# V projected in 128-token pieces, the head parities placed by VectorE's eviction

## What was changed

A V matmul takes 128 tokens as its stationary operand and all 128 channels of `Wv` as the moving one; a half takes 4 of them in place of 16. In PSUM the partitions are now the tokens of two chunks and the columns are all heads. The eviction is four operations of 64 partitions and 256 elements in place of two of 512: for each chunk `c` and each parity `e` it reads the 64 partitions of that chunk and writes the 64 partitions of that parity, which for `c != e` are the other half.

```diff
-                        o = Vz[rows, n, 8 * j:8 * j + 8, :, c, :]
-                        s = src[rows, :].rearrange("p (n h d) -> p n h d", n=8, d=D)
-                        bias = bv[rows, :].rearrange("p (h e d) -> p e h d", e=2, d=D)[:, c, None].to_broadcast([CH, 8, HP, D])
-                        ins = nc.vector.tensor_tensor(o, s, bias, ALU.add)
+                        for e in range(2):
+                            o = Vz[CH * e:CH * e + CH, n].rearrange("p (t c) h e d -> p c e t h d", c=2)[:, c, e, 4 * j:4 * j + 4]
+                            s = src[rows, :].rearrange("p (t h e d) -> p e t h d", h=HP, e=2, d=D)[:, e]
+                            bias = bv[rows, :].rearrange("p (h e d) -> p e h d", e=2, d=D)[:, e, None].to_broadcast([CH, 4, HP, D])
+                            ins = nc.vector.tensor_tensor(o, s, bias, ALU.add)
...
-                    for t in range(8):
-                        c0 = HALF * int(name[1]) + CH * t
-                        for e in range(2):
-                            ins = pe.matmul(dst[CH * e:CH * e + CH, CH * t:CH * t + CH], G[:, c0:c0 + CH],
-                                            WQKV[:, 2, :].rearrange("p (h e d) -> p e h d", e=2, d=D)[:, e], start=True, stop=True)
+                    for t in range(4):
+                        c0 = HALF * int(name[1]) + C * t
+                        ins = pe.matmul(dst[:, C * t:C * t + C], G[:, c0:c0 + C], WQKV[:, 2, :], start=True, stop=True)
```

## The computation

```python
N, C, T = 16, 128, 1024          # 8 heads of 16 channels, 16 chunks of 64 tokens
vh = (v.transpose(0, 2, 1) @ Wv.T + bv).reshape(N, nc, 64, 8, 16)
...
out = einsum('bnhqk,bnkhd->bnqhd', attn, vh)
```

## Baseline

| what | before |
|---|---|
| time, median of 3 | 495.49 us (494.56 to 497.06) |
| the profiled execution: time, span | 495.97 us, 494.2 us |
| granted TensorE clock, share of full | 0.983 |
| TensorE matmul busy | 439.2 us (89%) |
| VectorE busy | 344.0 us (70%) |
| ScalarE busy | 242.4 us (49%) |
| GpSimd busy | 271.8 us (55%) |
| V matmuls (line 808) | 1024 records, 36.9 us busy |
| V evictions (line 644) | 64 operations, 43.5 us busy, 680 ns each |

### One profiled run, no edit

How to read it: one execution, slowest core, us unless ns; L and a number is a source line. 1 busy time by engine, 2 the same in 40 slices (tenths; PEclk the granted TensorE clock), 3 DMA queues, 4 the chain that set the end, 5 groups by cost and what they waited for, 6 DMA issues and landing times.

```text
span 494.2 us, 19935 instructions
## 1 busy us (share of the span) xinstructions
PE 439.2 (89%) x8538; PEld 334.3 (68%) x8602; DVE 344.0 (70%) x637; ACT 242.4 (49%) x578; POOL 271.8 (55%) x261
## 2 busy tenths in 40 slices
PE   3779998999999999999999998999999899999881
PEld 0557777777767677777767776776777777677550
DVE  6524757686776768687676868767686876778665
ACT  1417464454736445562735456373546636364430
POOL 9033553657375465737555574745557564654651
PEclk9979999999999999999999999999999999999996
DMA  8464434544454454445445453644545364434122
GB/s 258 138 149 140 105 128 94 173 101 142 150 134 176 101 173 104 163 132 139 167 99 173 103 177 121 152 156 96 172 109 197 97 163 148 100 104 84 58 76 85
DMA packets 23096, 65.91 MB, mean 133 GB/s; under 512 B 5792, under 2 KB 6176, under 8 KB 23008
## 3 DMA queue, kind: packets, MB, share of 16 engines
q1 hardware_dynamic: 23008, 64.63, 45.6%
HBM read 43.63 MB, written 8.39 MB: 105 GB/s over the span
## 4 chain that ended last, share of the span: by engine, by line
PE 78%; DVE 8%; ACT 6%; issue 5%; DMA 1%; POOL 0%; SPq 0%; POOLq 0%; ACTq 0%; DVEq 0%
PE sc L853 13%; PE pv L875 7%; PE misc L808 7%; PE misc L770 6%; PE misc L796 6%; PE misc L755 6%; PE dn L886 5%; PE sc L861 5%; PE misc L757 4%; PE misc L756 4%; PE mx L843 3%; PE mx L839 3%; ACT PT L500 2%; ACT ks L454 2%; DVE nmx L653 2%
## 5 line engine op out<-in xcount | busy, mean ns | idle before, releaser
L372 POOL TENSOR_TENSOR mex<-nmx,i2b 128x512 bf16<-128x512 bf16 x128 | 131.1, 1045 | 160.9 <-DVE nmx L653 160.9
L500 ACT ACTIVATE PT<-sc,nb 128x256 f32<-128x256 f32 x256 | 103.7, 476 | 149.4 <-PE sc L861 149.4
L653 DVE TENSOR_REDUCE nmx<-mx 128x8 bf16<-128x512 f32 x128 | 82.0, 682 | 14.0 <-PE mx L843 13.8
L853 PE MATMUL sc<-Qz,ks 64*64 64x128 f32 x2048 | 70.7, 275 | 0.0
L853 PEld LDWEIGHTS sc<-Qz,ks 64*64 64x64 f32 x2048 | 55.2, 132 | 13.2 <-issue 13.2
L644 DVE TENSOR_TENSOR Vz<-misc,bv 64x512 f32<-64x512 f32 x64 | 43.5, 680 | 14.3 <-PE misc L808 13.8
L875 PEld LDWEIGHTS pv<-PT,Vz 128*32 128x32 f32 x2048 | 31.7, 109 | 20.0 <-issue 12.4
L875 PE MATMUL pv<-PT,Vz 128*32 128x64 f32 x2048 | 42.7, 222 | 2.7 <-ACT PT L500 2.7
L808 PE MATMUL misc<-first,G 128*64 128x64 f32 x1024 | 36.9, 225 | 8.9 <-DVE R L577 7.7
L379 POOL TENSOR_TENSOR R<-R,Y 128x512 f32<-128x512 f32 x30 | 43.6, 1454 | 1.7 <-DVE R L577 1.7
L808 PEld LDWEIGHTS misc<-first,G 128*64 128x64 f32 x1024 | 32.4, 138 | 17.8 <-DVE R L577 9.7
(11 more groups left out here) (103 smaller groups left out, 829.2 us busy)
## 6 DMA issues: line engine op xcount, KB each, us to landing
G<-g_in SPq DMA_DIRECT2D x16, 512.0 KB, 4.2
XT<-xT_in SPq DMA_DIRECT2D x16, 512.0 KB
GT<-gT_in SPq DMA_DIRECT2D x16, 512.0 KB
X<-x_in SPq DMA_DIRECT2D x16, 512.0 KB, 4.8
Qz<-qs SPq DMA_DIRECT2D x128, 64.0 KB, 2.4
maskb<-mask_in SPq DMA_DIRECT2D x16, 512.0 KB, 4.5
y_out<-R SPq DMA_DIRECT2D x15, 512.0 KB, 2.7
Kz<-kb SPq DMA_DIRECT2D x128, 32.0 KB, 2.3
```

Of the source, the lines that this page charges most:

```text
L372: nc.gpsimd.tensor_tensor(mex[:, n % 2, r], nmx[:, n % 2, r, :, None].to_broadcast([C, 2 * HR, CH]), i2b[:, None, :].to_broadcast([C, 2 * ...
L500: nc.scalar.activation(PT[:, n % 2, c].rearrange("p (r a) q -> p r (a q)", r=RG), SC[:, :, C * c:C * c + C], ACT.Exp, bias=col).then_inc(e ...
L653: nc.vector.tensor_reduce(nmx[:, n % 2, r, :], MX[r][:].rearrange("p (h k) -> p h k", k=CH), AX_X, ALU.max, negate=True).then_inc(mx_taken, 1)
L853: pe.matmul(SC[o, r, C * c:C * c + C], ks[k, par, tokens(s, c)], slots(Qz[par][k, :, tokens(s, c)], e), start=(c == 0), stop=False, skip_g ...
```

## On the chip

New time over old: 1.0089, so slower.

The kernel with the change takes 499.35 us (median of 6 runs, 498.44 to 501.09), the kernel before 494.82 us in the same comparison (494.37 to 497.06). The ratio is 1.0089, with a 95% interval of 1.0063 to 1.0115: 0.9% slower. A second comparison gave 499.07 against 495.76 us, 1.0084 (1.0062 to 1.0105).

What follows compares the result with a forecast made beforehand. TensorE, busy for 89% of the span, was taken to set the end. Per batch +0.29 - 0.23 = +0.06 us, +0.8 us over 14 batches, or about -1.8 us with overlapping evictions, led to 495.5 us, range 492.0 to 499.0.

Steps and rivals of the forecast that it cites:

- a loss of 0.06 us in each batch: Per batch: +0.29 us from the longer V0 eviction, -0.23 us from V1's matmuls; +0.8 us over 14 batches.
- the eviction: VectorE: four evictions of 64x256 at 0.41 us take 1.64 us without overlap, 0.29 us more than two of 64x512.
- the matmuls' gain: TensorE, each V stage: 8 records at 0.106 us take about 0.85 us in place of 1.08, removing 0.23 us.
- what VectorE's queue does to V1: The longer V0 eviction pushes R, which frees V1's PSUM bank, and so V1's start back by up to 0.29 us.
- time won by the V0 matmuls is lost: Whatever TensorE gains in V0 only lengthens V1's wait for R, 0.55 us in each of 14 batches.
- the equally longer V1 eviction cost nothing: The V1 eviction is 0.1 to 0.3 us longer, but VectorE has some slack ahead of what TensorE next needs.
- whether four operations would overlap: VectorE: with overlap the four evictions take perhaps 1.45 us in place of 1.64; the total is then about -1.8 us.
- the first front: The first batch's front may give 0.3 us back.
- The slower side: Evictions cost 0.5 us each instead of 0.41, adding 0.42 us per batch, near 501 us; slower by over 0.5%: chance 0.23.

## Afterwards

### Why the prediction was wrong

The forecast was 495.5 us, 492.0 to 499.0, from a loss of 0.06 us in each batch; the kernel took 499.35.

**The main cause, as measured.** The change makes VectorE evict V with four operations that change their partition half from one to the next. They did not overlap, and an eviction takes 1.69 us in place of 1.35: 0.14 us for having four operations in place of two, 0.20 for the changes of the half. The V0 eviction lies ahead, in VectorE's queue, of the operations that free the PSUM banks for the next matmul groups, and TensorE waits for them in every batch: 0.91 us in place of 0.56. With the eviction changed alone the kernel took 501.13 us against 495.68. With every operation writing the half that it reads (which puts half of V on the wrong partitions), and all else as in the change, an eviction took 1.49 us and the kernel 495.09 against 495.76: the loss was gone, as the matmuls' gain of 0.19 us in a batch covers the 0.14 that are left. The loss shows in two places: 0.16 us net in each steady batch (28.76 against 28.60 us), about 2.2 us over 14 periods, and a fall of TensorE's clock behind the longest of these waits, which made one period 30.29 us instead of 28.76, 1.5 us more.

**Right: what VectorE's queue does to V1.** It was said that V1 starts when VectorE's R is done, so that a longer V0 eviction pushes V1 back and time won by the V0 matmuls is lost. The wait did grow, to 12.9 us in all. With the eviction changed alone the period rose by 0.35 us, just what the V0 eviction is longer, so the equally longer V1 eviction cost nothing, as was said too. Whether a gain in V0 would be lost was not tested, as V0 gained nothing. With R put ahead of the maxima V1's wait vanished, but another bank's wait took its place (period 28.69 us); the forecast saw one wait where there is a queue with two.

**Right in size: the eviction.** 0.29 us more was forecast without overlap, 0.34 measured. The price was at hand, 0.41 us for 256 elements. But the forecast left open whether four operations would overlap, down to 1.45 us in all, and let this pull the time towards 495.5. The trace of before could have settled it: its two evictions of 64x512 took 1.35 us, twice the 680 ns of one, so with the half changing between them they did not overlap either. Two neighbours on the same partitions did: the maxima behind them, 682 ns each on the mean, took 1.28 us together, 0.08 us less than twice one.

```profile
220.76 1.28 DVE L653 TENSOR_REDUCE nmx<-mx 128x8 bf16<-128x512 f32 x2
```

The Trainium skill ("VectorE: DVE Perf Modes", section "Two Vector instructions with no wait between them") has it as a model that a Vector instruction whose input or output starts in another quadrant (32 partitions) than in the last one that read, or wrote, the same memory is held until the earlier ones have finished. By that rule the second, third and fourth operation are held, and only the third where each writes the half that it reads. The traces agree: starts 0.39 to 0.44 us apart at lengths of 0.38 to 0.43 with the halves changing, and two in 0.71 us with them kept.

**Mis-sized: the matmuls' gain.** The step "a V stage will take about 0.85 us, which removes 0.23 us" failed: V0 took 1.08 us and V1 0.99. It took the pace of M, 0.106 us per record, from the middle of a stream. M's first weight load ran under the matmul in front of it. A V stage starts behind a wait (of V0's weight load for 0.43 us): in the kernel after, V0's first record starts at 219.59, the second at 219.80, then one comes every 0.11 us, and the next group starts 0.2 us after the last of them. Behind V1 it starts 0.11 us after the last. V0 took 1.08 us to its follower, as before. V1 gave 0.09 us, and the group behind it 0.10, which the forecast had not named. With the matmuls changed alone the period fell by just this 0.19 us, to 28.41. The net per batch was therefore +0.34 - 0.19 = +0.15 us and not +0.06, which is about 1.3 us over 14 batches. This and the clock make the miss: 2.2 us in the batches and 1.5 us by the clock, added to the 494.82 us of before, give 498.5.

**Missed: the clock.** The sum put nothing for TensorE's clock, without a reason. In the three profiles in which V1's longest wait was 1.13 or 1.14 us (two of the whole change, one of the change in all batches but the first) the clock fell to 1.2 GHz for about 3.4 us behind it, and one period took 30.3 us. In the profiles in which that wait was shorter it did not fall there: 0.63 us before, 0.82 with the matmuls changed alone, 0.97 with the eviction changed alone, 0.96 with each operation writing the half that it reads. That the wait brings the fall rests on these cases; it was not varied by itself. The Trainium skill ("TensorE: Matmul & The Clock Gate", section "HAM oscillation — how this bites in real kernels") tells of waits for a DMA of several us, with TensorE idle, after which the next matmuls start at the lower clock. Here the fall came behind a much shorter wait, 1.13 us, with TensorE busy for 2.13 of the 3.60 us ahead of V1; behind the waits of 0.9 us in the later batches the clock stayed at 1.00.

**Not resolved: the first front.** 0.3 us back was thought possible there. With the change there alone the kernel took 495.63 us against 495.68, ratio 0.9979 to 1.0016, which is too wide to show 0.3 us.

**The rival that came nearest.** The slower side was put at 501 us, by operations of 0.5 us each. The side was right and the mechanism was not: one operation took 0.42 us, and no less where it kept its half.

What stays open: the medians differ by 4.5 us in one comparison and 3.3 in the other, and the periods, with the clock in them, account for 4.0 and 4.1 in the two profiles. The rest is the time ahead of the second M group, 37.2 us in the profile before and 38.1 and 36.5 in the two after; over all nine profiles it lay between 35.5 and 38.1 us. How the low-clock stretch in the first front, 6.8 or 10.2 us long, shares in this was not separated; both lengths came in profiles of kernels with the change.

### What to carry to other kernels

When an eviction is split so that its pieces alternate between partition halves, price each piece at its full length and give no credit for overlap; two neighbours in the trace that already switch halves show this beforehand. A longer operation on an engine that is only 70% busy is paid in full if its queue frees the PSUM bank that the busiest engine waits for; follow the queue up to every bank that it frees, and not just to the first. Take the price of a short group of matmuls behind a wait from such a group, and not from the pace in the middle of a stream.

### What the runs showed of the hardware

- VectorE reads one partition half and writes the other at no price: a median of 422 ns against 420 for 64x256 float32 from PSUM. A change of the half between two operations takes away an overlap of about 0.1 us: four took 1.69 us with three changes and 1.49 with one.
- In V0, 16 matmuls of 64 tokens by 64 channels took TensorE as long (1.08 us to the next group) as 4 of 128 by 128: a quarter of the instructions brought nothing there.
- A wait of 1.13 us in place of 0.63, in a stretch with other short waits, came with a stretch at 1.2 GHz, at the same batch in three profiles out of three, and this cost 1.5 us. Behind waits of 0.82 to 0.97 us at the same place in other kernels it did not come.
